# Perceiver attention on 8 cores: batch 1 projected before slot 0, its keys split on GpSimd, two buffers of probabilities, another order of the slots

## What was changed

The change does this:

1. **Order.** All keys and values of batch 1 are projected among the first six max units, ahead of `t` of slot 0 (before: within slots 0 and 1). In the slots, the max units, sums and shift product are in another order: three units stand ahead of `t(s + 1)` instead of two, and `P` of rounds 1 and 3 comes behind the scores X0 of the next slot. `f(0)` moves from slot 6 to slot 7.
2. **Banks.** Keys and values leave the ring and take banks 4 to 7 in turn (`SIDE`, `side_bank`, `side_free`).
3. **Batch 1's keys.** ACT writes them as f32 to `k_full`, and POOL (`split_keys`) makes both bf16 parts. The waits of ACT for the stack writes of batch 0 are gone, since batch 1 has buffers of its own.
4. **Probabilities** have two buffers (`s % 2`), and an exponential waits for the sums of slot s - 2 instead of s - 1.
5. **DMAs.** `wq` moves from ACT's queue to SP's, behind the context of batch 0. Both context loads of batch 1 follow it, ahead of the stack writes. `batch_stack` is cut into two halves, and these, `mid`, `rows` and `win` go ahead of the first three experts. The vector constants come with `x` (`first`), not with `early`.
6. **DVE** makes constants for the Mamba block (`mamba_constants`, `scaled_by_channel`) after the last max unit instead of within slots.

```diff
-    order += [("v", 0, 0), ("D", 4, 0)] + m(1) + [("v", 0, 1)]
-    order += m(3) + m(2) + [("D", 4, 0), ("t", 0, 0)] + m(LEAD - 2) + [("S", 0, X0)]
-    extra = {0: [("K", 1, 0), ("K", 1, 1)], 1: [("v", 1, 0), ("v", 1, 1)], 6: [("f", 0, 0)], 7: [None, None, None, ("f", 1, 0)]}
+    order += [("V", 0, 0), ("V", 0, 1), ("D", 3, 0)] + m(1) + [("V", 0, 2)] + m(1) + [("V", 0, 3), ("K", 1, 0)] + m(1)
+    order += [("K", 1, 1), ("K", 1, 2)] + m(1) + [("K", 1, 3), ("V", 1, 0), ("V", 1, 1)] + m(1) + [("V", 1, 2), ("V", 1, 3)]
+    order += m(1) + [("t", 0, 0), ("S", 0, X0)] + m(LEAD - 2)
     for s in range(SLOTS):
-        more = [[what] if what else [] for what in extra.get(s, [])] + 4 * [[]]
-        order += [("S", s, Y0)] + more[0] + m(1) + ([("P", s - 1, 2)] if s else [])
-        order += [("S", s, X1)] + more[1] + m(1) + [("P", s, 0)]
-        order += ([("t", s + 1, 0)] if s + 1 < SLOTS else []) + [("S", s, X2)] + more[2] + m(1)
-        order += [("P", s, 1), ("S", s, Y1)] + ([("S", s + 1, X0)] if s + 1 < SLOTS else [])
-        order += [("P", s, 3)] + m(1) + more[3]
+        more = s + 1 < SLOTS
+        order += m(1) + [("S", s, Y0)] + ([("P", s - 1, 2)] if s else [])
+        order += [("S", s, X1)] + m(2) + [("P", s, 0)] + ([("t", s + 1, 0)] if more else [("f", 0, 0)])
+        order += [("S", s, X2)] + m(1) + [("S", s, Y1)] + ([("S", s + 1, X0)] if more else [("f", 1, 0)])
+        order += [("P", s, 1), ("P", s, 3)]
...
+        def side_bank(what):
+            return ps[:, X_BANK + SIDE_AT[what] % 4, :]
+        def side_free(e, bank, before):
+            users = [o for o in SIDE[:before] if X_BANK + SIDE_AT[o] % 4 == bank]
+            if users and users[-1][:2] == ("K", 0):
+                e.wait_ge(s_klo, users[-1][2] + 1)
+            elif users:
+                e.wait_ge(s_moved, moved_count(users[-1]))
...
+            def load_rest():
+                sp.dma_start(wq[:], A["wq"]).then_inc(s_wq, 16)
+                load_ctx(P + LK, P + LK + 2 * CH, s_ctx1[0])
+                load_ctx(P + LK + 2 * CH, P + 2 * LK, s_ctx1[1])
...
             group_stack(1)
-            load_ctx(P + LK, P + LK + 2 * CH, s_ctx1[0])
             group_stack(2)
-            load_ctx(P + LK + 2 * CH, P + 2 * LK, s_ctx1[1])
             group_stack(3)
+            sp.dma_start(mid[:], A["mid"]).then_inc(s_mid, 16)
+            sp.dma_start(rows[:], A["rows"].to_broadcast([P, NR])).then_inc(s_rows, 16)
+            batch_stack(0)
+            sp.dma_start(win[:], A["win"]).then_inc(s_win, 16)
+            batch_stack(1)
             for e in range(NSTAGE):
                 load_expert(e)
-            sp.dma_start(mid[:], A["mid"]).then_inc(s_mid, 16)
-            sp.dma_start(rows[:], A["rows"].to_broadcast([P, NR])).then_inc(s_rows, 16)
-            sp.dma_start(win[:], A["win"]).then_inc(s_win, 16)
-            batch_stack()
...
+            def split_keys(c):
+                ks = new_chunk(c)
+                pool.wait_ge(s_moved, moved_count(("K", 1, c)))
+                pool.tensor_tensor(k_his[1][:, ks], k_full[:, ks], times_one([P, ks.stop - ks.start]),
+                                   ALU.mult).then_inc(s_split, 1)
+                pool.wait_ge(s_split, 2 * c + 1)
+                pool.tensor_tensor(k_los[1][:, ks], k_full[:, ks], k_his[1][:, ks], ALU.subtract).then_inc(s_split, 1)
+            split_keys(0)
+            split_keys(1)
             shift(0)
+            split_keys(2)
+            split_keys(3)
             shift(1)
             split_expert(0)
             shift(2)
...
-            act.dma_start(x[:], A["x"]).then_inc(s_x, 16)
+            act.dma_start(first[:], A["first"]).then_inc(s_x, 16)
             act.dma_start(early[:], A["early"]).then_inc(s_early, 16)
-            act.dma_start(wq[:], A["wq"]).then_inc(s_wq, 16)
...
-                if s:
-                    act.wait_ge(s_pv, max(sums_done(s - 1, r) for p, r in PARTS[u]))
+                if s >= 2:
+                    act.wait_ge(s_pv, max(sums_done(s - 2, r) for p, r in PARTS[u]))
```

More of the change, by code:

```diff
@@ L93 @@
 SCRIPT = script()
-RING = [what for what in SCRIPT if what[0] not in "SPDt" and what[:2] != ("K", 0)]
+SIDE = [what for what in SCRIPT if what[0] in "KV"]
+SIDE_AT = {what: n for n, what in enumerate(SIDE)}
+RING = [what for what in SCRIPT if what[0] not in "SPDtKV"]
 RING_AT = {what: n for n, what in enumerate(RING)}
@@ L244, in program @@
         s_stack = [sem(f"s_stack{s}") for s in range(G)]
-        s_stack1 = sem("s_whole1")
+        s_stack1 = [sem(f"s_whole1_{h}") for h in range(2)]
+        s_moved, s_side, s_split = [sem("s_" + n) for n in "moved side split".split()]
         (s_init, s_values, s_ones, s_pconst, s_ln, s_xn, s_qlow, s_khi, s_klo, s_qm0, s_qm, s_rowmax,
@@ L321, in first_stack @@
                 sp.wait_ge(s_ones0, 1)
-                for term, kind in enumerate((k_hi, k_hi, k_lo)):
-                    if kind is k_hi:
+                for term in range(3):
+                    if term < 2:
                         sp.wait_ge(s_khi, 2 * half + 2)
@@ L488, in fill @@
                         last = pe.matmul(o[:, P * g:P * g + P], wq[:, g, :], xnT[:], start=True, stop=True)
[L489 to L502, removed]
-                        ks = new_chunk(2 * i + c)
-                        last = pe.matmul(both[:, c, 0:ks.stop - ks.start], wk, ctx_in[:, 1, ks], start=True, stop=True)
                 elif kind == "m":
@@ L533, in fill, with project @@
                 last.then_inc(s_filled, 1)
-            def keys(c):
-                ks = new_chunk(c)
-                for before in range(c + 1):
-                    pe.wait_ge(s_ctx0[before], 16)
-                pe.matmul(ps[:, X_BANK + c, 0:ks.stop - ks.start], wk, ctx_in[:, 0, ks],
-                          start=True, stop=True).then_inc(s_keys, 1)
+            def project(what):
+                kind, b, i = what
+                o = side_bank(what)
+                side_free(pe, X_BANK + SIDE_AT[what] % 4, SIDE_AT[what])
+                if kind == "K":
+                    ks = new_chunk(i)
+                    for before in range(i + 1 if b == 0 else 0):
+                        pe.wait_ge(s_ctx0[before], 16)
+                    if b:
+                        pe.wait_ge(s_ctx1[i // 2], 16)
+                    last = pe.matmul(o[:, 0:ks.stop - ks.start], wk, ctx_in[:, b, ks], start=True, stop=True)
+                else:
+                    pe.wait_ge(s_wq, 16)
+                    for k in tiles_of(i):
+                        n, ks = keys_of(k), slice(k * P, k * P + keys_of(k))
+                        if b:
+                            pe.wait_ge(s_ctx1[0], 16)
+                            pe.wait_ge(s_ctx1[1], 16)
+                        last = pe.matmul(o[0:n, P * (k % 4):P * (k % 4) + P], ctx_in[:, b, ks], wv, start=True, stop=True)
+                last.then_inc(s_side, 1)
             def turn(s):
@@ L768, in later_keys, with move @@
-            def later_keys(o, h):
-                for g in range(1, G):
-                    act.wait_ge(s_stack[g], 48)
-                for half in range(2):
-                    act.wait_ge(s_first[half], 48)
-                for c in range(2):
-                    ks = new_chunk(2 * h + c)
-                    nc.scalar.activation(k_hi[:, ks], o[:, c, 0:ks.stop - ks.start], ACT.Identity,
-                                         bias=vec(V_BK)).then_inc(s_khi, 1)
+            def move(what):
+                kind, b, i = what
+                act.wait_ge(s_side, SIDE_AT[what] + 1)
+                o = side_bank(what)
+                if kind == "K":
+                    ks = new_chunk(i)
+                    if b == 0:
+                        nc.scalar.activation(k_his[0][:, ks], o[:, 0:ks.stop - ks.start], ACT.Identity,
+                                             bias=vec(V_BK)).then_inc(s_khi, 1)
+                    else:
+                        nc.scalar.activation(k_full[:, ks], o[:, 0:ks.stop - ks.start], ACT.Identity,
+                                             bias=vec(V_BK)).then_inc(s_moved, 1)
+                else:
+                    n, m = len(tiles_of(i)), keys_of(tiles_of(i)[-1])
+                    to = values[0:m, b, 4 * i:4 * i + n, :].rearrange("p k (g c) -> p (k g) c", c=VW)
+                    nc.scalar.copy(to[:, :, 1:VW],
+                                   o[0:m, 0:P * n].rearrange("p (a c) -> p a c", c=PAIR)).then_inc(s_moved, 1)
@@ L779, in read @@
             def read(what):
                 kind, a, i = what
-                if kind not in "qK" and not by_act(what):
+                if kind != "q" and not by_act(what):
                     return
-                both = filled(act, what)
-                o = both[:, 0, :]
-                if kind == "K":
-                    later_keys(both, i)
+                o = filled(act, what)[:, 0, :]
                 if kind == "x":
@@ L792, in read @@
```

(12 more changed lines are left out.)

114 lines of the change are left out of this document (59 added, 55 removed).

## The computation

```
q = split_heads(query @ Wq.T + bq); k = split_heads(key @ Wk.T + bk); v = split_heads(value @ Wv.T + bv)
scores = einsum('bhqd,bhkd->bhqk', q, k) / sqrt(8)
out = einsum('bhqk,bhkd->bhqd', softmax(scores), v)   # then @ Wo.T + bo, added to x
```

## Baseline

| | us |
|---|---|
| median of 3 runs | 118.72 |
| range of the runs | 117.2 to 119.1 |
| the profiled execution's own time | 117.47 |
| its span (first to last instruction of the slowest core, core 6) | 115.7 |
| spans of the eight cores | 113.1 to 115.7 |
| granted TensorE clock, mean over the span, core 6 | 0.956 |
| PE busy, share of the span | 84% |
| DVE, ACT, POOL busy | 56%, 51%, 37% |

### Its profile

The page is one execution under the profiler, slowest core; times in us unless marked ns, Lnnn a source line. Parts: engine busy times, 40 slices in busy tenths (PEclk is TensorE's granted clock), DMA queues, the critical chain, the costliest instruction groups (busy, mean ns, idle before and its releaser), DMA issues.

```text
span 115.7 us, 3201 instructions; the slowest of 8 cores (113.1 to 115.7 us)
## 1 busy us (share of the span) xinstructions
PE 97.2 (84%) x1245; PEld 67.8 (59%) x1245; DVE 65.1 (56%) x161; ACT 59.2 (51%) x128; POOL 43.3 (37%) x63
## 2 busy tenths in 40 slices
PE   5789864993999996969597978976998898999991
PEld 4347632632367653535263645655986685999991
DVE  4237679407474478784868730054542506888592
ACT  2129520516456775756476668511746073556450
POOL 7176001000910824664375559926193501200000
PEclk9999997559589999999999999999999999999999
DMA  3981269669098996463004130000000000000000
GB/s 42 204 223 36 84 147 242 211 203 359 5 360 201 267 273 175 148 204 148 26 0 127 16 114 0 6 0 0 6 0 0 0 0 0 6 0 8 0 3 23
DMA packets 5023, 11.18 MB, mean 97 GB/s; under 512 B 822, under 2 KB 2174, under 8 KB 4894
## 3 DMA queue, kind: packets, MB, share of 16 engines
q1 hardware_dynamic: 4576, 10.51, 30.8%
q10 hardware_dynamic: 432, 0.47, 1.5%
HBM read 8.45 MB, written 0.07 MB: 74 GB/s over the span
## 4 chain that ended last, share of the span: by engine, by line
PE 57%; DMA 10%; DVE 10%; SPq 7%; issue 7%; ACT 4%; POOL 2%; ACTq 0%; DVEq 0%
PE ps L591 13%; PE ps L575 6%; DMA k_words<-k_lo 6%; PE ps L514 5%; PE ps L730 5%; DMA early<-in_early 5%; SPq L333 4%; PE ps L499 3%; PE ps L716 3%; DVE half_max L985 3%; PE ps L633 2%; PE ps L722 2%; PE ps L717 2%; SPq L327 2%; ACT probs L821 2%
## 5 line engine op out<-in xcount | busy, mean ns | idle before, releaser
L985 DVE TENSOR_REDUCE half_max<-ps 128x2 f32<-128x802 f32 x32 | 31.0, 988 | 9.6 <-PE ps L514 9.4
L821 ACT ACTIVATE probs<-ps 128x1024 f32<-128x1024 f32 (+2 forms) x40 | 27.4, 726 | 7.5 <-PE ps L575 7.4
L591 PE MATMUL ps<-probs,values 128*17 128x128 f32 (+1 forms) x416 | 19.5, 283 | 1.0 <-issue 0.4
L472 PE MATMUL ps<-spin 128*128 128x256 bf16 x91 | 13.6, 298 | 2.4 <-DVE spin L898 1.2
L406 POOL TENSOR_SCALAR shiftT<-row_max 128x2 bf16<-128x2 f32 x8 | 1.8, 225 | 36.7 <-DVE row_max L990 36.7
L514 PE MATMUL ps<-k_words,q_m 64*128 64x401 bf16 x64 | 12.0, 360 | 3.0 <-DVE half_max L985 2.5
L575 PE MATMUL ps<-q_sc,k_words 64*128 64x128 bf16 (+1 forms) x208 | 13.8, 228 | 0.3 <-ACT probs L821 0.2
L591 PEld LDWEIGHTS ps<-probs,values 128*17 128x17 f32 (+1 forms) x416 | 10.0, 99 | 6.9 <-issue 5.6
L575 PEld LDWEIGHTS ps<-q_sc,k_words 64*128 64x128 bf16 (+1 forms) x208 | 8.6, 99 | 6.0 <-ACT probs L821 3.2
L415 POOL TENSOR_TENSOR w_lo<-wgu,w_hi 128x684 bf16<-128x684 f32 x8 | 11.9, 1484 | 0.6
L472 PEld LDWEIGHTS ps<-spin 128*128 128x128 bf16 x91 | 9.3, 107 | 4.4 <-DVE spin L898 1.2
(11 more groups left out here) (177 smaller groups left out, 150.3 us busy)
## 6 DMA issues: line engine op xcount, KB each, us to landing
wgu<-in_wgu SPq DMA_DIRECT2D x8, 342.0 KB, 7.1
w<-in_w SPq DMA_DIRECT2D x1, 1368.0 KB
k_words<-k_hi SPq DMA_DIRECT2D x2, 400.2 KB, 2.9
cw_all<-in_cw SPq DMA_DIRECT2D x1, 768.0 KB, 7.5
k_words<-k_hi SPq DMA_DIRECT2D x6, 100.1 KB, 3.1
front<-in_ctx SPq DMA_DIRECT2D x2, 200.5 KB, 6.0
front<-in_ctx SPq DMA_DIRECT2D x1, 401.0 KB, 3.7
k_words<-k_lo SPq DMA_DIRECT2D x1, 400.2 KB, 3.7
```

What stands on the lines that cost most here:

```text
L472: pe.matmul(bank[:, 0, 0:256], spin[:, 0:P], spin[:], start=True, stop=True)
L591: last = pe.matmul(ps[at:at + VW, SUMS_BANK, 0:P], values[0:m, b, k, first:first + VW], half_probs(p, r)[0:m, P * c:P * c + P], start=(k < 2),
L821: nc.scalar.activation(to, of, ACT.Exp, scale=float(HD) ** -0.5).then_inc(s_exp, 1)
L985: dve.tensor_reduce(half_max[:, a % 2, i, :], both[:, :, 0:CH], AX.X, ALU.max).then_inc(s_by_dve, 1)
```

## On the chip

New time over old: 0.953, so faster.

The changed kernel took 112.9 us (median of four runs, 111.83 to 114.12), the kernel before 118.5 beside it. The ratio is 0.953 (95% interval 0.940 to 0.966). The forecast was 109 us, in a range from 104.5 to 114. So the sign and the range held, but the gain is 4.7% where I had forecast 8%. The profiled execution took 112.9 us, with a span of 111.1 on core 3, the slowest.

A forecast was written before the change was run, and what follows sets the result against it. It took PE as the longest of three close engines. The profiled 117.47 us less a gain of 10.1 gave 107.4, plus 1.5 for the clock 108.9, so 109 us, range 104.5 to 114.

The forecast's parts named there:

- Start costs nothing, first unit at 13.3: Up to the first max unit: context loads ahead of the stack writes cost nothing, since PE has work until 13.3 us.
- 9.75 us of work until turn 0, at full clock: First unit to turn of slot 0: projections and six units fill PE for 9.75 us without pause, turn at 23.0.
- Slot 0 in 4.0 us: Turn of slot 0 to turn of slot 1: from 23.0 to 27.0 us, with none of the old waits.
- The new wait: Ahead of slot 2's turn: shift 2 waits behind expert 0's split, load landing after 5.5 us; turn at 34.8, 3.1 later.
- Clock behind the wait, 1.5 us: After PE's pause at slot 2's turn: 3.6 us at clock 0.60, 1.5 us of work lost, counted once.
- Steady period of 4.7: Steady slots: three units ahead of the turn remove the 0.68 us shift wait; period 4.7 us, between 4.48 and 5.16.
- The rival of a loop that doesn't tighten: Steady slots keep 5.16 or 5.75 us, adding 2.3 to 5.2 us, so 111 to 114 us; chance 0.20.
- Five periods of 4.7: From slot 2's turn to slot 7's: five periods of 4.7 us put the turn of slot 7 at 58.3 us.
- Second buffer gives nothing: Steady slots: the second buffer of probabilities gains nothing, as earlier sums already precede the scores on PE.
- 7.07 to the last copy: Turn of slot 7 to last copy: stays 7.07 us as before, with the last copy at 65.4.
- a longer landing: Upper end of the range: expert 0's load lands after 7.1 us, adding 1.6 us.
- a longer dip of the clock: Upper end of the range: a longer slow stretch of the clock behind the wait, adding 1.6 us.

The follow-up runs named there:

- The early load: Changed kernel with expert 0's load issued right behind the third group's stack write instead of behind nine other DMAs: 111.69 us, ratio 0.941.
- the best kernel: Changed kernel with expert 0's load issued early and the MLP and w2 loads moved behind those of experts 3 to 5: 105.34 us, ratio 0.895.

## Looking back

### Why the prediction was right, and where it missed

- **Start costs nothing, first unit at 13.3.** On the median core it started at 13.59 (14.23 before), as predicted. On core 3, which set the time, it was 15.65, 2.3 late. On that core the first stack writes landed 1.8 to 1.9 us after issue, behind a context that was in by 11.9 us, so the context ahead of them is not the cause: `early` came 1.4 us later than on core 5, and four key products took 2.87 us where that core took 1.88. The kernel before spreads as much (12.96 to 15.49). The sum was made on core 6 of before, which started at 13.73. The term that missed is the start of the slowest core: 2.3 us. Before, slot 0 took up part of a late start: from first unit to turn 1 the four cores that start late needed 14.9 to 15.1 us and the others 15.8 to 17.3. With the change all eight need 13.66, so a late start goes into the time in full.
- **9.75 us of work until turn 0, at full clock.** 9.63 to 9.65 on all cores, granted clock 1.00. Right.
- **Slot 0 in 4.0 us.** 4.03. Right.
- **The new wait.** The expert landed 5.7 us after its issue (5.5 assumed), and slot 1 took 7.81 us on core 3 (7.8 by the sum). The early load showed the cause, and the reordered POOL queue that it lies in the queue's order.
- **Clock behind the wait, 1.5 us.** Right in kind, too small: slot 2 took 7.00 on core 3 against 4.42 undisturbed, 2.6 us lost. The edit with dummy products gives 2.3 by medians. The row I took it from, 3.6 us at 0.60, was cut at a length of my own choice, and the slow stretch is a whole slot.
- **Steady period of 4.7.** Undisturbed slots take 4.42 to 4.73. The rival of a loop that doesn't tighten is refuted; the old inner order put back gives 5.18.
- **"Five periods of 4.7" without another disturbance.** This is the step that failed in its mechanism. Slot 4 took 6.28 on core 3, because PE waited 1.7 us for its own instructions. No term, rival or bound held that. A rule of thumb like mine, to extend the undisturbed period, leaves out what a faster PE runs into: the old loop came later to the same place in its stream, and the kernel before has only a pause of 0.4 us there, on two of eight cores.
- **Second buffer gives nothing; 7.07 to the last copy.** The single buffer left the slots as they were; to the last copy it was 6.85.

The misses on core 3 add up: 2.3 for the start, 0.8 for slot 2 (7.00 against 6.2), 1.1 for slots 3 to 6 (19.91 against 18.8), less 0.2 at the end, make 4.0 us. The predicted 108.9 less the 1.8 us around the span is 107.1; the span was 111.1. The range held partly by luck: its upper end was made of a longer landing, a longer dip of the clock and a period of 5.16, while most of what came, the late start and PE's pause for instructions, had no term in it.

The gain that was expected and didn't come is there to be had, with more: moving six loads in SP's queue turns 113 us into 105.3.

What stays open is why the key products on a late core take half as long again, with a granted clock of 1.00 in the rows. And ahead of number 627 three cores of the best kernel still idle for 0.6, 0.9 and 1.4 us, each until 2.2 to 2.5 us after a 16 KB packet starts; no edit tested these by themselves.

### What to carry to other kernels

When a change makes an engine faster, list what that engine will now reach sooner: not only operands, but its own instructions, which come over the same DMA engines as the weights. Here a pause that no semaphore explained, and that stayed at the same instruction count when work was put in front of it, was a wait for code. Move bulk loads that nothing needs yet away from it. On an engine that works in order, put nothing that waits for a load ahead of a short operation that others wait for.

### What the runs showed of the hardware

- One late 16 KB packet of instructions stops PE in the midst of a group for up to 3.1 us, at the same count (866 to 871) in the change and in six of its edits. Two pauses of about 3 us, on core 3 with the early expert and with w2 read twice, were each followed by a stretch at reduced clock (0.66 over 4.6 us and 0.50 over 5.5 us), so such a pause costs more than its length: slot 4 took 9.18 us with the early expert alone and 4.55 with the late loads too.
- 1368 KB of reads, needed by nobody, cost some 4 us of kernel time (109.85 against 105.34, ratios 0.928 and 0.895) and 3.4 us of slot 4, where the pause is.
- A pause of 3.3 us cost another 2.3 to 2.6 us of clock, and 24 dummy products in it bought that back in full (slot 2 at 4.41), for 0.55 us more in slot 1.
